# Eight-core audio block: token-major queries, one wide mask product per unit of scores, reordered exponentials, and a band product streamed twice

## The chip, the cores and the metric

One Trainium2 chip, all 8 NeuronCores (two dies of four). The batch of 32 sequences is split over the cores, four to a core, and no core talks to another. The time is the device time of the slowest core, in microseconds (us). 76.42 us is the median of three runs of the kernel before (76.24 to 76.47).

## The reference, cut to what matters

```python
y = swapaxes(x, 1, 2)                     # x: 32 x 256 x 256
for _ in range(2): y = low_pass_stride_2(y, h0)   # 8 taps: 256 -> 131 -> 69 tokens
h = swapaxes(y, 1, 2)                     # 32 x 69 x 256
q, k, v = split(layernorm(h) @ W.T + b)   # 16 heads of 16
wei = softmax(where(causal, q @ k.T / 4, -inf))
h = h + wei @ v
z = depthwise_conv3(bit_linear(layernorm(h), w1))  # 256 -> 1024
h = h + bit_linear(silu(z), w2)           # 1024 -> 256
```

`bit_linear` rounds each token's activations to 8 bits by the token's largest value and the weights to -1, 0 or 1 by their mean magnitude.

## The kernel before

Each engine has one program written out by hand, and semaphores order them. All of a core's four sequences (index j) have T = 69 tokens.

**Band product and tokens.** Both low-pass stages are folded into one 256 x 69 matrix. TensorE first runs eight products of 512 columns on ones (`keep_clock`, line 223: its result is never read), then builds the folded matrix from two banded matrices in `bank[7]` (line 390: four float32 products of 69 moving columns, each of which is two instructions in the trace), one more `keep_clock`, and after ScalarE has copied the matrix to `TT` (line 573) it applies it to the four sequences (`tokens`, line 229, 16 instructions of 256 columns). VectorE, GpSimd and ScalarE normalise the result, TensorE turns it (line 238) and projects it to q and k (`project`, line 247) and to v (`project_v`, line 255).

**Scores.** Attention runs in eight units (unit = sequence j, half m of the 16 heads). `fill` (VectorE for units 0 and 1, line 690; GpSimd for units 2 to 7, line 949) spreads q over `qblk`: 8 heads x 69 tokens = 552 columns, head outermost, each column holding q in its own head's 16 rows and zeros in the others. `scores` takes these in five chunks of 128 columns. Each chunk gets first a bfloat16 product of 69 columns that writes the causal mask (`rows` picks each row of scores its token, line 273), then the float32 product with k (line 275, two instructions of 69 columns, each after a load of 128 weight columns). The five chunks lie beside each other in one bank, 345 columns.

**Softmax.** VectorE takes each row's maximum (`largest`, line 696) and subtracts it (`shift`, line 704), TensorE turns the five chunks back (`turn_scores`, line 290) to 69 keys x 552, ScalarE takes the exponentials (`exponentials`, line 502) into `pT`, and TensorE multiplies by v head by head (`values`, line 303; head i reads `pT[:, unit % 2, i*T:(i+1)*T]`). A column of ones in v gives the sums. Then `keep_o` (ScalarE, line 510), `turn_o` (TensorE, line 315), `attended` (VectorE, lines 711 and 713) and `residual` (GpSimd, line 957).

**The order on TensorE** in this stage is scores(0), scores(1), projections of the second pair, v, turn_scores(0), then for n = 0 to 8: scores(n+2), turn_o where due, turn_scores(n+1), values(n). After values(1) stands `sum_weights` (line 382), which waits for three passes of ScalarE over the weights (`absolute`, line 559) that stand between the first exponentials: keep_v(0), absolute(0), exponentials(0), absolute(1), exponentials(1), absolute(2). Later ScalarE's queue has keep_v(1), sign_weights(0,1), exponentials(5), sign_weights(1,0), exponentials(6), keep_o(2), exponentials(7).

**Feed-forward.** Eight blocks of 128 hidden channels for each pair of sequences, TensorE to ScalarE and VectorE for the three-tap convolution, GpSimd for one of the taps, a running maximum on VectorE (line 787), rounding, second product (line 373). TensorE has spare time here and fills it with `keep_clock`.

Of the kernel before, what the change touches and what calls it, by code (L numbers as in the profile page):

```python
# [20 lines left out]
HT = NH // NT  # L21
# [3 lines left out]
FLAT = HT * T  # L25
QC = -(-FLAT // P)
# [6 lines left out]
IDENT, HEADS, BQK = 0, P, P + HT  # L33
CW, CB = BQK + 4, BQK + 4 + FK * 3
EARLY = CB + FK
CAUSAL, BV = 0, T
LATE = BV + C

# [14 lines left out]

def build(nc, x, bands, early, late, wqkT, wvT, w1T, w2T, out):
    with ExitStack() as ctx:
        def sb(name, shape, dt=F32):
            return ctx.enter_context(nc.sbuf_tensor(name, shape, dt))

        def sem(name):
            return ctx.enter_context(nc.semaphore(name))  # L60
# [8 lines left out]
        big = sb("big", [P, LATE])  # L69
        idf = small[:, IDENT:IDENT + P]  # L70
# [4 lines left out]
        w2q = sb("w2q", [P, FK, C], BF16)  # L75
        rows = sb("rows", [T, QC * P + T], BF16)
        causal = sb("causal", [T, T], BF16)
        ones = sb("ones", [P, P])
# [12 lines left out]
        yb = sb("yb", [T, B, C])  # L91
# [15 lines left out]
        pT = sb("pT", [T, 2, FLAT])  # L107
# [36 lines left out]
        c_taps, c_early, c_late = sem("c_taps"), sem("c_early"), sem("c_late")  # L144
        c_wqk, c_wv, c_w1, c_w2 = sem("c_wqk"), sem("c_wv"), sem("c_w1"), sem("c_w2")
# [31 lines left out]
        def tok(j):  # L177
            return slice(j * T, (j + 1) * T)
# [40 lines left out]
        def _(pe):  # L219
            def keep_clock(n, at):  # L220

                for _ in range(n):
                    pe.matmul(bank[at], idle[:].broadcast_to((P, P)), idle[:].broadcast_to((P, 512)), start=True, stop=True, skip_group_check=True)  # L223
# [34 lines left out]
            def scores(unit):  # L258

                j, m = of(unit)  # L260
                if unit < 2:
                    pe.wait_ge(k_kept, m + 1)
                    pe.wait_ge(y_bias, unit + 1)
                else:
                    pe.wait_ge(s_sub, unit - 1)

                if unit < BY_DVE:
                    pe.wait_ge(q_dve, unit + 1)
                else:
                    pe.wait_ge(q_pool, unit - BY_DVE + 1)  # L270
                bk = bank[2 + unit % 2]
                for c in range(QC):
                    pe.matmul(bk[:, c * T:(c + 1) * T], rows[:, c * P:(c + 1) * P], causal[:], start=c == 0, stop=False,  # L273
                              skip_group_check=True)
                    mm = pe.matmul(bk[:, c * T:(c + 1) * T], qblk[:, m, j, c * P:(c + 1) * P], k[:, m, tok(j)],  # L275
                                   start=False, stop=c == QC - 1, skip_group_check=True)
                mm.then_inc(s_pe, 1)
# [110 lines left out]
            for c in range(2):  # L388
                for b in range(2):
                    mm = pe.matmul(bank[7][:, c * T:(c + 1) * T], f1[:, b, c:N:2], f2[:, b], start=b == 0, stop=b == 1)  # L390
            mm.then_inc(TT_pe, 1)
# [15 lines left out]
            turn_xn(3)  # L407
            pe.wait_ge(c_cast, 3)
            scores(0)
# [51 lines left out]
            spread_scale(0)  # L461
            keep_clock(6, 0)
            turn_max(1)
# [9 lines left out]
        def _(act):  # L473
# [23 lines left out]
            def exponentials(unit):  # L497

                act.wait_ge(t_pe, unit + 1)
                if unit >= 2:  # L500
                    act.wait_ge(oT_pe, unit - 1)
                act.activation(pT[:, unit % 2], pair[2 + unit % 2][0:T].rearrange("p a n -> p (a n)")[:, 0:FLAT],  # L502
                               ACT.Exp).then_inc(p_done, 1)

# [63 lines left out]

            act.dma_start(small[:], early).then_inc(c_early, 16)
            act.wait_ge(c_fill, 2)  # L570
            act.activation(unused[:], ones[0:1, 0:1], ACT.Exp)
            act.wait_ge(TT_pe, 1)
            act.copy(TT[:], bank[7][:, 0:2 * T].rearrange("p (c t) -> p c t", t=T)).then_inc(TT_done, 1)
            act.wait_ge(c_early, 16)
# [82 lines left out]
        def _(dve):  # L657
# [23 lines left out]
            def add_bias(j, n):  # L681

                dve.wait_ge(xn_done, n)
                dve.tensor_tensor(yb[:, j], bank[j][0:T, 0:C], big[0:T, BV:BV + C], ALU.add).then_inc(y_bias, 1)

            def fill(unit):

                j, m = of(unit)
                dve.wait_ge(q_kept, 2 * (j // 2) + m + 1)
                dve.tensor_tensor(qblk[:, m, j, 0:FLAT].rearrange("p (h t) -> p h t", t=T), q[:, m, tok(j)].unsqueeze(1).broadcast_to((P, HT, T)),  # L690
                                  small[:, HEADS:HEADS + HT].unsqueeze(2).broadcast_to((P, HT, T)), ALU.mult).then_inc(q_dve, 1)

# [125 lines left out]
            def result(j):  # L818
# [7 lines left out]

            dve.wait_ge(c_early, 16)
            dve.tensor_copy(rows[:, 0:9 * T].rearrange("p (n t) -> p n t", t=T),
                            idf[0:T, 0:T].unsqueeze(1).broadcast_to((T, 9, T))).then_inc(c_cast, 1)
            dve.tensor_copy(rows[:, 9 * T:10 * T], idf[0:T, 0:T]).then_inc(c_cast, 1)  # L830
            first_stats(0)
# [85 lines left out]
        def _(pool):  # L917
# [109 lines left out]
```

## Time and profile before

| | |
|---|---|
| median of three runs | 76.42 us (76.24 to 76.47) |
| the profiled execution's own time | 76.21 us |
| span from first to last instruction, slowest core (core 7) | 74.3 us |
| spans of cores 0 to 7 | 74.1, 72.2, 72.7, 74.3, 72.9, 72.9, 72.2, 74.3 us |
| busy on core 7: TensorE, weight loads | 64.6 us (87%), 48.7 us (66%) |
| busy on core 7: VectorE, ScalarE, GpSimd | 52.0 us (70%), 36.9 us (50%), 25.2 us (34%) |
| mask products, line 273 | 40 instructions, 198 ns each |
| score products, line 275 | 80 instructions, 288 ns each |
| exponentials, line 502 | 8 instructions, 623 ns each |

A row of the timeline gives start and length in us, engine, line, operation, the program's names out<-in, shapes and count; in brackets the idle time before it and what ended it. A start in these rows is given from the span's start. The length of a matmul holds its way through the array, so two neighbours overlap: what a stream of them costs is read from the starts. The column of the granted clock reads 1.00 nearly everywhere; whether TensorE runs at 1.2 or at 2.4 GHz is read from how far equal products stand apart. All rows are of core 7 unless the line above them says otherwise.

### The profile page before, as it was taken

To read this page: it belongs to the slowest core of one execution; us is meant where nothing else is said; L and a number is where in the kernel's file an instruction comes from. 1 tells how busy PE (TensorE), PEld (TensorE's weight loads), DVE (VectorE), ACT (ScalarE), POOL (GpSimd) and SP (SyncE) were. 2 spreads that over 40 slices of the span, in tenths; PEclk is the share of its full clock that TensorE was granted. 3 is DMA by queue.
4 is the path that set the end of the run, shared out by engine and by line. 5 is a ranking of instruction groups with operands and counts; after the bars stand their busy time and mean duration, and the time that the engine had idled before them with its cause. 6 is when DMAs were issued, how large, how long until landed. Compare 5 with 4: busy or idle time off the path is not lost.

```text
span 74.3 us, 1492 instructions; the slowest of 8 cores (72.2 to 74.3 us)
## 1 busy us (share of the span) xinstructions
PE 64.6 (87%) x542; PEld 48.7 (66%) x542; DVE 52.0 (70%) x150; ACT 36.9 (50%) x83; POOL 25.2 (34%) x40
## 2 busy tenths in 40 slices
PE   4999999899999999999999999959889989278620
PEld 2375564999978889889678667827677663165500
DVE  1040367699900557889997599999997999999740
ACT  3401007950629972553099637987869873204000
POOL 7800046294597000302032035143222225902500
PEclk9999999999999999999999999999999999999999
DMA  1799999994000000000000000000000000000033
GB/s 11 228 190 206 275 310 344 349 304 135 10 0 0 0 0 9 0 0 4 0 0 9 0 0 4 0 0 0 0 9 0 0 0 0 0 0 0 1 75 76
DMA packets 3137, 4.74 MB, mean 64 GB/s; under 512 B 229, under 2 KB 2041, under 8 KB 3131
## 3 DMA queue, kind: packets, MB, share of 16 engines
q1 hardware_dynamic: 2892, 4.49, 21.6%
q10 hardware_dynamic: 239, 0.16, 0.9%
q8 instruction: 4, 0.07, 0.3%
q14 instruction: 2, 0.02, 0.1%
HBM read 4.37 MB, written 0.28 MB: 63 GB/s over the span
## 4 chain that ended last, share of the span: by engine, by line
PE 58%; DVE 29%; issue 4%; ACT 3%; POOL 1%; DVEq 1%
PE pair L275 14%; PE pair L223 7%; PE pair L229 7%; PE pair L247 5%; PE pair L290 5%; PE pair L255 5%; DVE sl L773 4%; PE pair L345 3%; DVE hq L816 3%; PE pair L303 3%; PE pair L273 3%; DVE sl L777 2%; PE pair L390 2%; DVE sl L787 2%; DVE u L809 2%
## 5 line engine op out<-in xcount | busy, mean ns | idle before, releaser
L223 PE MATMUL pair<-idle 128*128 128x512 bf16 x44 | 15.7, 432 | 0.9 <-DVE idle L824 0.9
L275 PE MATMUL pair<-k,qblk 128*128 128x69 f32 x80 | 12.3, 288 | 0.0
L345 PE MATMUL pair<-xdT,w 128*128 128x138 f32 x64 | 10.8, 291 | 1.8 <-DVE sl L777 0.9
L345 PEld LDWEIGHTS pair<-xdT,w 128*128 128x128 f32 x64 | 9.3, 190 | 4.0 <-DVE sl L777 2.3
L275 PEld LDWEIGHTS pair<-k,qblk 128*128 128x128 f32 x80 | 11.6, 192 | 0.0
L949 POOL TENSOR_TENSOR qblk<-q,small 128x552 f32<-128x552 f32 x6 | 7.5, 1274 | 3.2 <-ACT q L489 3.2
L696 DVE TENSOR_REDUCE mx<-pair 128x5 f32<-128x345 f32 x8 | 4.1, 510 | 5.8 <-PE pair L275 5.8
L528 ACT ACTIVATE sl<-pair,small,taps_w 128x138 f32<-128x138 f32 x16 | 7.1, 461 | 1.6 <-PE pair L345 1.6
L273 PE MATMUL pair<-causal,rows 69*128 69x69 bf16 x40 | 7.9, 198 | 0.0
L957 POOL TENSOR_TENSOR h<-att,yb 69x256 f32<-69x256 f32 x4 | 2.9, 723 | 13.3 <-DVE att L713 13.2
L223 PEld LDWEIGHTS pair<-idle 128*128 128x128 bf16 x44 | 4.6, 109 | 3.9 <-issue 1.7
L502 ACT ACTIVATE pT<-pair 69x552 f32<-69x552 f32 x8 | 5.0, 623 | 4.3 <-PE pair L290 4.3
L290 PE MATMUL pair<-small,sc 128*69 128x128 f32 (+1 forms) x40 | 6.3, 270 | 0.2 <-DVE sc L704 0.2
L290 PEld LDWEIGHTS pair<-small,sc 128*69 128x69 f32 (+1 forms) x40 | 4.6, 140 | 2.0 <-issue 1.3
L273 PEld LDWEIGHTS pair<-causal,rows 69*128 69x128 bf16 x40 | 5.6, 141 | 0.4
L773 DVE SCALAR_TENSOR_TENSOR sl<-pair,taps_w,sl 128x136 f32<-128x136 f32 x16 | 5.2, 350 | 0.8 <-ACT tap L537 0.8
L929 POOL TENSOR_TENSOR sl<-sl,tap 128x136 f32<-128x136 f32 x7 | 3.2, 451 | 7.4 <-DVE sl L773 7.4
L373 PE MATMUL pair<-w2q,hq 128*69 128x256 bf16 x32 | 4.4, 276 | 1.0 <-DVE hq L816 0.9
L229 PE MATMUL pair<-xin,TT 128*69 128x256 f32 x16 | 5.1, 489 | 0.0
L921 POOL TENSOR_TENSOR h_rs<-h_ve,half 69x1 f32<-69x1 f32 x4 | 2.2, 544 | 7.7 <-DVE h_ve L665 7.7
L921 POOL TENSOR_TENSOR y_rs<-y_ve,half 69x1 f32<-69x1 f32 x4 | 2.2, 547 | 7.4 <-DVE y_ve L665 7.4
L477 ACT ACTIVATE xn<-pair,y_sh,y_rs 69x256 f32<-69x256 f32 x4 | 2.1, 561 | 4.8 <-DVE y_sh L679 4.8
(92 smaller groups left out, 123.3 us busy)
## 6 DMA issues: line engine op xcount, KB each, us to landing
xin<-in_x SPq DMA_DIRECT2D x4, 256.0 KB, 5.3
w<-in_w1T SPq DMA_DIRECT2D x1, 1024.0 KB, 11.3
w<-in_w2T SPq DMA_DIRECT2D x1, 1024.0 KB, 14.1
wqk<-in_wqkT SPq DMA_DIRECT2D x1, 512.0 KB, 7.9
wv<-in_wvT SPq DMA_DIRECT2D x1, 256.0 KB, 9.2
fb<-in_bands SPq DMA_DIRECT2D x1, 181.5 KB
big<-in_late SPq DMA_DIRECT2D x1, 162.5 KB, 8.0
out<-res SPq DMA_DIRECT2D x1, 128.0 KB
```

The lines of the kernel that those rows point to most:

```text
L223: pe.matmul(bank[at], idle[:].broadcast_to((P, P)), idle[:].broadcast_to((P, 512)), start=True, stop=True, skip_group_check=True)
L229: mm = pe.matmul(bank[j][0:T, 0:C], TT[:, c], xin[:, j, c], start=c == 0, stop=c == 1)
L273: pe.matmul(bk[:, c * T:(c + 1) * T], rows[:, c * P:(c + 1) * P], causal[:], start=c == 0, stop=False, skip_group_check=True)
L275: mm = pe.matmul(bk[:, c * T:(c + 1) * T], qblk[:, m, j, c * P:(c + 1) * P], k[:, m, tok(j)], start=False, stop=c == QC - 1, skip_group_ch ...
L290: mm = pe.transpose(flat[0:T, c * P:c * P + n], sc[0:n, unit % 2, c], idf[0:n, 0:n])
L345: mm = pe.matmul(bank[FFN_BANKS[n % len(FFN_BANKS)]][:, 0:width(g)], w1[:, c, m * P:(m + 1) * P], xdT[:, c, toks(g)], start=c == 0, stop=c ...
L373: mm = pe.matmul(bank[OUT_BANKS[j]][0:T, 0:C], hq[:, m, tok(j)], w2q[:, m], start=m == 0, stop=m == FK - 1)
L502: act.activation(pT[:, unit % 2], pair[2 + unit % 2][0:T].rearrange("p a n -> p (a n)")[:, 0:FLAT], ACT.Exp).then_inc(p_done, 1)
L528: act.activation(sl[:, SLOTS[g][m], toks(g)], bank[FFN_BANKS[n % len(FFN_BANKS)]][:, 0:width(g)], ACT.Identity, bias=small[:, CB + m:CB + ...
L773: dve.scalar_tensor_tensor(out=c[:, :, 1:T], in0=h[:, :, 0:T - 1], scalar=taps_w[:, 3 * m:3 * m + 1], in1=c[:, :, 1:T], op0=ALU.mult, op1= ...
L921: pool.tensor_tensor(rs[:, j:j + 1], ve[:, j:j + 1], half[:, j:j + 1], ALU.pow).then_inc(done, 1)
L949: pool.tensor_tensor(qblk[:, m, j, 0:FLAT].rearrange("p (h t) -> p h t", t=T), q[:, m, tok(j)].unsqueeze(1).broadcast_to((P, HT, T)), smal ...
```

## The change

- `qblk` and so the rows of the scores are laid out with the head innermost (token, head) in place of (head, token). A chunk of 128 rows is then 16 tokens x 8 heads.
- The mask: one product per unit, 345 columns, 16 rows deep: `masks_bf[:, 0:128]` repeats each of 16 tokens over 8 heads, the rest holds the mask of all five chunks. It comes from a new input of 16 x 473 float32 (30 KB), loaded through ScalarE's queue and cast by VectorE; the former casts `rows` (two) and `causal` are gone, and `late` shrinks from 325 to 256 columns.
- ScalarE reads the turned scores in order and writes the exponentials in (head, token) order, so that neighbours in the input go 69 elements apart in `pT`.
- The band product streams its 69 columns twice (138 moving columns), and the copy to `TT` takes the first half.
- Ten `keep_clock` products in place of six after `spread_scale(0)`.

```diff
-                for c in range(QC):
-                    pe.matmul(bk[:, c * T:(c + 1) * T], rows[:, c * P:(c + 1) * P], causal[:], start=c == 0, stop=False,
-                              skip_group_check=True)
+                pe.matmul(bk[:, 0:QC * T], masks_bf[:, 0:P], masks_bf[:, P:], start=True, stop=False, skip_group_check=True)
+                for c in range(QC):
                     mm = pe.matmul(bk[:, c * T:(c + 1) * T], qblk[:, m, j, c * P:(c + 1) * P], k[:, m, tok(j)],
                                    start=False, stop=c == QC - 1, skip_group_check=True)
...
-                    mm = pe.matmul(bank[7][:, c * T:(c + 1) * T], f1[:, b, c:N:2], f2[:, b], start=b == 0, stop=b == 1)
+                    mm = pe.matmul(bank[7][:, c * 2 * T:(c + 1) * 2 * T], f1[:, b, c:N:2], f2[:, b].unsqueeze(1).broadcast_to((HALF1, 2, T)),
+                                   start=b == 0, stop=b == 1)
...
-            pe.wait_ge(c_cast, 3)
+            pe.wait_ge(c_cast, 1)
...
-            keep_clock(6, 0)
+            keep_clock(10, 0)
...
-                act.activation(pT[:, unit % 2], pair[2 + unit % 2][0:T].rearrange("p a n -> p (a n)")[:, 0:FLAT],
-                               ACT.Exp).then_inc(p_done, 1)
+                act.activation(pT[:, unit % 2].rearrange("p (h t) -> p t h", t=T),
+                               pair[2 + unit % 2][0:T].rearrange("p a n -> p (a n)")[:, 0:FLAT].rearrange("p (t h) -> p t h", h=HT), ACT.Exp).then_inc(p_done, 1)
...
+            act.dma_start(masks_in[:], masks).then_inc(c_masks, 16)
...
-                dve.tensor_tensor(qblk[:, m, j, 0:FLAT].rearrange("p (h t) -> p h t", t=T), q[:, m, tok(j)].unsqueeze(1).broadcast_to((P, HT, T)),
-                                  small[:, HEADS:HEADS + HT].unsqueeze(2).broadcast_to((P, HT, T)), ALU.mult).then_inc(q_dve, 1)
+                dve.tensor_tensor(qblk[:, m, j, 0:FLAT].rearrange("p (t h) -> p t h", h=HT), q[:, m, tok(j)].unsqueeze(2).broadcast_to((P, T, HT)),
+                                  small[:, HEADS:HEADS + HT].unsqueeze(1).broadcast_to((P, T, HT)), ALU.mult).then_inc(q_dve, 1)
...
-            dve.wait_ge(c_early, 16)
-            dve.tensor_copy(rows[:, 0:9 * T].rearrange("p (n t) -> p n t", t=T),
-                            idf[0:T, 0:T].unsqueeze(1).broadcast_to((T, 9, T))).then_inc(c_cast, 1)
-            dve.tensor_copy(rows[:, 9 * T:10 * T], idf[0:T, 0:T]).then_inc(c_cast, 1)
+            dve.wait_ge(c_masks, 16)
+            dve.tensor_copy(masks_bf[:], masks_in[:]).then_inc(c_cast, 1)
...
-            dve.tensor_copy(causal[:], big[0:T, CAUSAL:CAUSAL + T]).then_inc(c_cast, 1)
```

GpSimd's `fill` changes as VectorE's does.

## Rows read from the trace of the kernel before

**Rows 1.** The page: the chain that ended last, shares by engine.
```profile
PE 58%; DVE 29%; issue 4%; ACT 3%; POOL 1%; DVEq 1%
```
**Rows 2.** All cores: span and mean granted clock.
```profile
core 6: 72.2 us, clock 1.000
core 7: 74.3 us, clock 1.000
```
**Rows 3.** Timeline of TensorE's products on core 7, start.
```profile
0.94 3.60 PE L223 MATMUL pair<-idle 128*128 128x512 bf16 x8 [0.94 <-DVE idle L824]
4.32 1.81 PE L390 MATMUL pair<-fb 66*128 66x69 f32 x8
5.93 0.63 PE L223 MATMUL pair<-idle 128*128 128x512 bf16 x1
6.50 5.13 PE L229 MATMUL pair<-xin,TT 128*69 128x256 f32 x16
11.47 0.60 PE L223 MATMUL pair<-idle 128*128 128x512 bf16 x2
```
**Rows 4.** The same on core 6.
```profile
4.32 1.05 PE L390 MATMUL pair<-fb 66*128 66x69 f32 x8
5.21 0.38 PE L223 MATMUL pair<-idle 128*128 128x512 bf16 x1
...
9.38 0.60 PE L223 MATMUL pair<-idle 128*128 128x512 bf16 x2
```
**Rows 5.** Timeline of TensorE's products, one unit of scores (unit 3).
```profile
25.15 0.20 PE L273 MATMUL pair<-causal,rows 69*128 69x69 bf16 x1
25.19 0.42 PE L275 MATMUL pair<-k,qblk 128*128 128x69 f32 x2
...
26.59 0.78 PE L290 MATMUL pair<-small,sc 128*69 128x128 f32 x5
```
**Rows 6.** Timeline of ScalarE, 6 to 42 us.
```profile
6.18 0.28 ACT L573 COPY TT<-pair 128x138 f32<-128x138 f32 x1 [3.50 <-PE pair L390]
...
23.72 0.61 ACT L502 ACTIVATE pT<-pair 69x552 f32<-69x552 f32 x1
24.23 1.05 ACT L559 ACTIVATE wabs<-w 128x1024 f32<-128x1024 f32 x1
...
26.73 0.20 ACT L559 ACTIVATION_READ_ACCUMULATOR wabs<-w 128x1 f32 x1
...
39.24 1.14 ACT L567 ACTIVATE w2q<-w,magic 128x1024 bf16<-128x1024 f32 x1
40.56 0.63 ACT L502 ACTIVATE pT<-pair 69x552 f32<-69x552 f32 x1 [0.18 <-PE pair L290]
41.09 0.38 ACT L510 COPY oT<-pair 128x276 f32<-128x276 f32 x1
```
**Rows 7.** Timeline of TensorE's products that wait for ScalarE.
```profile
27.68 0.38 PE L382 MATMUL pair<-wsum,ones 128*128 128x4 f32 x2
...
41.83 0.66 PE L315 MATMUL pair<-small,oT 128*69 128x128 f32 x4
```
**Rows 8.** Timeline of VectorE: a fill, the last maximum of scores, two running maxima.
```profile
15.34 1.31 DVE L690 TENSOR_TENSOR qblk<-q,small 128x552 f32<-128x552 f32 x1
...
39.94 0.52 DVE L696 TENSOR_REDUCE mx<-pair 128x5 f32<-128x345 f32 x1 [0.34 <-PE pair L275]
...
57.01 1.40 DVE L787 TENSOR_REDUCE amx<-sl 128x138 f32<-128x690 f32 x1
...
63.24 0.61 DVE L787 TENSOR_REDUCE sl<-sl 128x138 f32<-128x414 f32 x1
```
**Rows 9.** Timeline of GpSimd: fills of units 2 and 3, first residual.
```profile
14.47 3.15 POOL L949 TENSOR_TENSOR qblk<-q,small 128x552 f32<-128x552 f32 x2 [1.35 <-ACT q L489]
...
30.77 0.73 POOL L957 TENSOR_TENSOR h<-att,yb 69x256 f32<-69x256 f32 x1 [7.01 <-DVE att L713]
```
**Rows 10.** Timeline of TensorE's products: late in the feed-forward.
```profile
64.64 0.44 PE L355 MATMUL pair<-small,amx 128*69 128x128 f32 x2 [1.65 <-DVE amx L787]
```

More of the change, by code:

```diff
@@ L35 @@
 EARLY = CB + FK
-CAUSAL, BV = 0, T
-LATE = BV + C
+TB = P // HT
 TAP1, TAP2, PADDED = 2 * L1, HALF1 - 1, 4 * L1
@@ L51, with build @@
 SLOTS = ((0, 1, 2, 3, 5, 6, 7, 8), (0, 1, 2, 3, 5, 6, 8, 9))
-def build(nc, x, bands, early, late, wqkT, wvT, w1T, w2T, out):
+def build(nc, x, bands, early, late, masks, wqkT, wvT, w1T, w2T, out):
     with ExitStack() as ctx:
@@ L68, in build @@
         small = sb("small", [P, EARLY])
-        big = sb("big", [P, LATE])
+        big = sb("big", [P, C])
         idf = small[:, IDENT:IDENT + P]
@@ L75, in build @@
         w2q = sb("w2q", [P, FK, C], BF16)
-        rows = sb("rows", [T, QC * P + T], BF16)
-        causal = sb("causal", [T, T], BF16)
+        masks_in = sb("masks_in", [TB, P + QC * T])
+        masks_bf = sb("masks_bf", [TB, P + QC * T], BF16)
         ones = sb("ones", [P, P])
@@ L141, in build @@
         bank = [pair[i // 2][:, i % 2] for i in range(8)]
-        c_taps, c_early, c_late = sem("c_taps"), sem("c_early"), sem("c_late")
+        c_taps, c_early, c_late, c_masks = sem("c_taps"), sem("c_early"), sem("c_late"), sem("c_masks")
         c_wqk, c_wv, c_w1, c_w2 = sem("c_wqk"), sem("c_wv"), sem("c_w1"), sem("c_w2")
@@ L572, in _ @@
             act.wait_ge(TT_pe, 1)
-            act.copy(TT[:], bank[7][:, 0:2 * T].rearrange("p (c t) -> p c t", t=T)).then_inc(TT_done, 1)
+            act.copy(TT[:], bank[7][:, 0:4 * T].rearrange("p (c t) -> p c t", t=2 * T)[:, :, 0:T]).then_inc(TT_done, 1)
             act.wait_ge(c_early, 16)
@@ L683, in add_bias @@
                 dve.wait_ge(xn_done, n)
-                dve.tensor_tensor(yb[:, j], bank[j][0:T, 0:C], big[0:T, BV:BV + C], ALU.add).then_inc(y_bias, 1)
+                dve.tensor_tensor(yb[:, j], bank[j][0:T, 0:C], big[0:T], ALU.add).then_inc(y_bias, 1)
             def fill(unit):
@@ L948, in fill @@
                 pool.wait_ge(q_kept, 2 * (j // 2) + m + 1)
-                pool.tensor_tensor(qblk[:, m, j, 0:FLAT].rearrange("p (h t) -> p h t", t=T), q[:, m, tok(j)].unsqueeze(1).broadcast_to((P, HT, T)),
-                                   small[:, HEADS:HEADS + HT].unsqueeze(2).broadcast_to((P, HT, T)), ALU.mult).then_inc(q_pool, 1)
+                pool.tensor_tensor(qblk[:, m, j, 0:FLAT].rearrange("p (t h) -> p t h", h=HT), q[:, m, tok(j)].unsqueeze(2).broadcast_to((P, T, HT)),
+                                   small[:, HEADS:HEADS + HT].unsqueeze(1).broadcast_to((P, T, HT)), ALU.mult).then_inc(q_pool, 1)
             def residual(j):
@@ L987, in shape_constants @@
     heads[np.arange(P), np.arange(P) // HS] = HS ** -0.5
-    causal = np.zeros((P, T), np.float32)
-    causal[:T] = np.where(np.arange(T)[None, :] > np.arange(T)[:, None], np.float32(-1e30), np.float32(0))
-    return np.eye(P, dtype=np.float32), heads, causal
+    token = np.arange(QC)[None, :] * TB + np.arange(TB)[:, None]
+    causal = np.where(np.arange(T) > token[:, :, None], np.float32(-1e30), np.float32(0)).reshape(TB, QC * T)
+    block = np.repeat(np.eye(TB, dtype=np.float32), HT, 1)
+    return np.eye(P, dtype=np.float32), heads, np.concatenate([block, causal], 1)
 def kernel(x, L0_tok_h0, L0_attn_W, L0_attn_b, L0_ffn_w1, L0_ffn_conv_w, L0_ffn_conv_b, L0_ffn_w2):
@@ L996 @@
     from concourse.bass_utils import run_bass_kernel_spmd
-    ident, heads, causal = shape_constants()
+    ident, heads, masks = shape_constants()
     x, b, h0, wT = np.asarray(x), np.asarray(L0_attn_b), np.asarray(L0_tok_h0), np.asarray(L0_attn_W).T
@@ L1013 @@
         "early": np.concatenate([ident, heads, bqk, conv_w, conv_b], 1),
-        "late": np.concatenate([causal, np.broadcast_to(b[2 * C:], (P, C))], 1),
+        "late": np.broadcast_to(b[2 * C:], (P, C)),
+        "masks": masks,
         "wqkT": wT[:, :2 * C], "wvT": wT[:, 2 * C:],
```

## The prediction

> **What bounds the kernel now.** I read the chain of waits first: TensorE carries 58% of it, VectorE 29%, ScalarE 3% [rows 1]. In order of time it stays on TensorE without a gap up to 37 us and on VectorE from about 45 us. A cheaper stretch of TensorE before 37 us thus moves the end, until another queue fills the room.
>
> Then the spans of all cores, and here lies the larger matter: core 6 needs 72.2 us and core 7 74.3 us for the same program at the same granted clock column [rows 2]. The timelines of both show where. The product `tokens` (line 229, 16 instructions of 256 columns, each streaming twice, since the operands are float32) begins at 6.50 us on core 7 and is followed at 11.47 us: 4.97 us [rows 3]. At 2.4 GHz 16 x 512 columns take 3.41 us, with some ns each 3.46; at 1.2 GHz 6.83 us. So core 7 ran about 7 of the 16 at the lower level and its clock rose near 9.5 us. On core 6 the band product (line 390) already ran at the higher one: its eight instructions take 5.21 - 4.32 = 0.89 us against 5.93 - 4.32 = 1.61 us on core 7 [rows 3, 4]. After `tokens` both cores need the same: 74.3 - 11.47 = 62.8 and 72.2 - 9.38 = 62.8 us [rows 2 to 4]. The 2.1 us between the cores are all made before 12 us, and the time of the program is that of a core whose clock rose late.
>
> What did TensorE do before? Up to 4.3 us both ran unbroken products of 512 columns. On core 7 the band product then followed at the low clock, eight products of 2 x 69 columns: 115 ns of columns every 201 ns, the rest weight loads, and after one more product a wait for ScalarE's copy [rows 3, 6]. Only the unbroken `tokens` behind it brought the rise.
>
> **The change part by part.**
>
> *Band product.* 2 x 138 columns at 1.2 GHz are 230 ns for each instruction, more than the 201 ns between them now: 8 x 0.23 = 1.84 us, +0.23 us at the low level. At the high level 115 ns of columns against 111 ns apart now [rows 4]: 8 x 0.12, under +0.1 us. The copy reads as many elements as before. What it buys is that TensorE streams columns through the stretch in which core 7 had gaps, as it does in `tokens`, after which the clock rose. If it has risen by the start of `tokens` (6.50 + 0.23 = 6.73 us), that product ends at 6.73 + 3.46 = 10.19 us in place of 11.47: -1.28 us. The input isn't late for that: core 6 had all of it and was through at 9.38 us [rows 4]. Bounds: +0.23 us (the clock rises no earlier) and -1.28 us. I take -1.28: the band product was the only broken stretch between two unbroken ones. One doubt stays: it is 66 rows deep, `tokens` 128. The early cores lose 0.1 us and stay ahead of 10.19 us, so the slowest still decides.
>
> *Mask products.* A unit of scores takes 26.59 - 25.15 = 1.44 us: five times a mask product and two score products [rows 5]. The score products alone should stand 111 ns apart, as the eight of the band product at the high clock do, which have the same form but for their depth (a load of 128 float32 columns, 69 moving) [rows 4]: 10 x 0.111 = 1.11 us. The wide mask streams 345 columns in 0.144 us, under which the first load lies. Sum 1.26 us, -0.18 us a unit, -1.44 us over eight. Bounds: no gain (score products in today's rows stand about 128 ns apart, if one takes the mask product as only the 35 ns from 25.15 to 25.19: 0.144 + 1.28 = 1.42 us) and -0.24 us (nine loads, one stream of 60 ns: 1.20 us). I take 1.26, measured on the same shape.
>
> *Exponentials.* Input order stays, output neighbours are 69 elements apart. Now 0.61 to 0.63 us for 552 elements [rows 6]. Nothing on ScalarE writes so. The nearest rows are VectorE's running maxima, which read with gaps: 414 elements in 0.61 us, no dearer than 345 adjacent ones in 0.52, but 690 in 1.40 us [rows 8]. At 1.3 ns an element from 414 on, 690 would be 0.97 us; the excess is 0.43 us, 0.62 ns each, 0.34 us for 552. Taking the whole step, (1.40 - 0.61)/276 = 2.86 ns an element, against ScalarE's (1.05 - 0.61)/472 = 0.93 [rows 6], it is +1.06 us. Ends 0 and +1.06; I take +0.4, near the excess.
>
> The Trainium skill, page Vector Engine (DVE) Microarchitecture Reference, section Measured stream behaviour on trn2, speaks against this edit: a destination that hops at every element costs 1.71 ns per column where pairs of adjacent words cost 1.05. By its figures, an estimate, the exponentials would be 0.36 us dearer. No trace here shows a ScalarE write of that kind.
>
> *Where that lands.* ScalarE has two tight stretches. First: keep_v(0), absolute(0), exponentials(0), absolute(1), exponentials(1), absolute(2), ending 26.93 us, and `sum_weights` at 27.68 waits for it [rows 6, 7]. It starts 0.33 us earlier (units 0 and 1; a little is lost to the second fill, which ends at 16.65 us [rows 8]), gains 0.8 and ends at 27.40: `sum_weights` starts at 27.45, 0.23 us ahead of today where TensorE alone would give 0.7. Units 4 to 6 add 0.54: 0.77 ahead at 37 us. Second: sign_weights(0,1), exponentials(5), sign_weights(1,0), exponentials(6), keep_o(2), before turn_o(2). Exponentials(6) start at 40.56 - 0.18 (idle) - 0.77 + 0.4 = 40.01, keep_o(2) at 40.94 and it ends at 41.32; turn_o(2) at 41.38 against 41.83 [rows 6, 7]: 0.45 us ahead. Of 1.44 us on TensorE 0.45 reach the end, since VectorE's chain starts from turn_o(2).
>
> *The rest at nothing, and its price.* GpSimd's fills take 1.57 us each, six of them, with 7.01 us idle behind [rows 9]: they could grow by about 1.1 us each. VectorE's two fills write in order and already read one operand repeated; each 0.1 us more is 0.1 us on scores(0) or (1). The 30 KB transfer for the mask goes ahead of most weights, its cast is due only at 15 us and VectorE is free before 8; if it delays the band matrices by more than the 0.2 us from 4.32 to the end of the warm-up products, it costs that. The issue stands on ScalarE's queue before a 3.50 us idle [rows 6]. Four more `keep_clock` products are 0.87 us under a wait of 1.65 us [rows 10]; they hold the clock there and take nothing.
>
> Sum: 76.21 (the profiled execution) - 1.28 - 0.45 = 74.5 us. The profiled execution lies 0.2 us under the median, so I say 74.6.
>
> **Rivals.**
> - *Exponentials cost little (up to +0.2 us).* For it: the 414-element row [rows 8]. Both stretches of ScalarE fit, and TensorE's gain goes through until VectorE binds, which idles only 0.34 us before the last maximum [rows 8] and follows from unit 5 on: 6 x 0.18 + some of 0.34, 1.25 us. 76.4 - 1.28 - 1.25 = 73.9 us.
> - *The clock rises no earlier.* For it: the depth of 66 rows. 76.4 + 0.23 - 0.45 = 76.2 us at worst, 75.5 where it rises midway.
> - *The score products don't close up.* Unit 1.42 us: absolute(2) ends 0.8 later at 27.73, exponentials(6) 40.88, turn_o(2) 42.24, 0.41 late: 76.4 - 1.28 + 0.41 = 75.5 us. Against it: 0.89 us for eight on core 6.
> - *Slower: the scattered write takes +0.95 us or more.* `sum_weights` waits to 28.55, 0.87 late; at 37 us 0.33 late; two exponentials add 1.9, so turn_o(2) is 1.9 late: 76.4 - 1.28 + 1.9 = 77.0 us. It decides from +0.8 us. For it: 2.86 ns an element at the far end.
>
> **How the numbers follow.** Forecast 0.38 (own range 74.1 to 75.1), cheap exponentials 0.20, clock not earlier 0.16, no closing up 0.08, dear write 0.13, other (fills, transfer) 0.05. 73.6 to 76.2 leaves out the dear write and part of the others. 0.3% is 0.23 us, about what a measurement here can tell. Faster: 0.38 + 0.20 + 0.08 + 0.10 of the clock case + 0.02 = 0.78; same 0.07; slower 0.15.
>
> **What would show it.** Every core's `tokens` in 3.5 to 4 us from first start, ending by 10.3 us; spans of all cores within 1 us of each other; a unit of scores at 1.26 us, its score products 111 ns apart; exponentials near 1.0 us; `sum_weights` released by ScalarE; turn_o(2) 0.45 us ahead relative to the end of `tokens`. Wrong if a core still has 0.427 us between its `tokens` instructions after 7 us, or if exponentials stay at 0.62 or go over 1.4 us.

## The result: 1.2% slower where 2.4% faster was forecast

The kernel after takes 77.26 us (median of 4 runs, 77.05 to 77.68) against 76.44 us (76.24 to 76.50, 4 runs) on the same chip: ratio 1.0119, 95% interval 1.0072 to 1.0165. That is outside the range of 73.6 to 76.2 us. Its profiled execution took 77.05 us, with a span of 75.2 us on core 3, the slowest. Ratios with an interval, here and below, leave out executions that stand out as slow, such as those with a lower granted clock on some cores; medians are of all runs unless the text says otherwise.

The chain of waits by engine, against [rows 1]: TensorE and VectorE lost share, ScalarE more than doubled its own.

```profile
PE 55%; DVE 27%; ACT 7%; issue 6%; POOL 1%; DVEq 1%
```

The spans of the cores, against [rows 2]. Forecast were spans within 1 us of each other; cores 3 and 4 still need 75 us, the others 73.2 to 74.3. Core 0, at 74.3 us, had the high clock before `tokens`, but waited 1.42 us there for its input.

```profile
core 3: 75.2 us, clock 0.995
core 4: 75.1 us, clock 0.995
```

TensorE's products on core 3 (start, length, line, shapes, count, idle before). Lines have moved: `keep_clock` is L222, `tokens` L228, `turn_xn` L237, the mask L271, the score products L273, `turn_scores` L288, `values` L301, `turn_o` L313, `sum_weights` L380, the band product L388.

```profile
4.33 2.13 PE L388 MATMUL pair<-fb 66*128 66x138 f32 x8
6.25 0.63 PE L222 MATMUL pair<-idle 128*128 128x512 bf16 x1
6.82 4.99 PE L228 MATMUL pair<-xin,TT 128*69 128x256 f32 x16
11.65 0.60 PE L222 MATMUL pair<-idle 128*128 128x512 bf16 x2
...
15.33 0.41 PE L237 MATMUL pair<-small,xn 69*128 69x69 f32 x4
15.68 0.32 PE L271 MATMUL pair<-masks_bf 16*128 16x345 bf16 x1
15.93 1.33 PE L273 MATMUL pair<-k,qblk 128*128 128x69 f32 x10
17.19 0.32 PE L271 MATMUL pair<-masks_bf 16*128 16x345 bf16 x1
17.43 1.33 PE L273 MATMUL pair<-k,qblk 128*128 128x69 f32 x10
18.60 2.10 PE L246 MATMUL pair<-xT,wqk 128*128 128x138 f32 x16
...
22.98 0.32 PE L271 MATMUL pair<-masks_bf 16*128 16x345 bf16 x1
23.22 1.33 PE L273 MATMUL pair<-k,qblk 128*128 128x69 f32 x10
24.39 0.78 PE L288 MATMUL pair<-small,sc 128*69 128x128 f32 x5
25.30 0.45 PE L301 MATMUL pair<-pT,v 69*32 69x69 f32 x16
25.68 0.32 PE L271 MATMUL pair<-masks_bf 16*128 16x345 bf16 x1
...
28.22 0.36 PE L380 MATMUL pair<-wsum,ones 128*128 128x4 f32 x2
...
42.64 0.66 PE L313 MATMUL pair<-small,oT 128*69 128x128 f32 x4 [0.22 <-ACT oT L509]
```

The reader is to see four things. The band product takes 6.25 - 4.33 = 1.92 us, 240 ns for 2 x 138 columns: still the low clock. `tokens` takes 11.65 - 6.82 = 4.83 us, so the clock rose in the middle of it, near 9.6 us, as it did before (4.97 us from 6.50 on give 9.6 by the same reckoning [rows 3]). A unit of scores takes 24.39 - 22.98 = 1.41 us against 1.44 [rows 5]. The first score product begins 0.24 us after the mask product, whose 345 columns need 0.144; read one by one, the second begins 0.17 us after the first (23.22, 23.39, 23.50 us and so on), and the other eight stand 0.11 us apart. And `tokens` ends 0.18 us later than before, while the span behind it is 75.2 - 11.65 = 63.55 us against 62.83: 0.72 of the loss lies there.

ScalarE on core 3, against [rows 6]:

```profile
22.54 0.58 ACT L494 COPY v<-pair 69x512 f32<-69x512 f32 x1 [1.43 <-PE pair L254]
23.02 1.06 ACT L558 ACTIVATE wabs<-w 128x1024 f32<-128x1024 f32 x1
...
24.07 1.12 ACT L501 ACTIVATE pT<-pair 69x552 f32<-69x552 f32 x1
25.00 1.05 ACT L558 ACTIVATE wabs<-w 128x1024 f32<-128x1024 f32 x1
...
27.94 0.18 ACT L558 ACTIVATION_READ_ACCUMULATOR wabs<-w 128x1 f32 x1
...
39.28 1.13 ACT L501 ACTIVATE pT<-pair 69x552 f32<-69x552 f32 x1
40.21 1.11 ACT L566 ACTIVATE w2q<-w,magic 128x1024 bf16<-128x1024 f32 x1
41.22 1.14 ACT L501 ACTIVATE pT<-pair 69x552 f32<-69x552 f32 x1
42.15 0.44 ACT L509 COPY oT<-pair 128x276 f32<-128x276 f32 x1
```

An exponential takes 1.12 to 1.14 us in place of 0.61 to 0.63. Since neighbours overlap, what it costs the queue is read from the starts: 25.00 - 24.07 = 0.93 us against 24.23 - 23.72 = 0.51, thus +0.42 us. From 37.7 us on the chain runs through this queue, where before it ran through TensorE:

```profile
38.23 0.76 ACT w L566
...
39.28 1.13 ACT pT L501
40.41 0.70 ACT w2q L566
...
41.22 0.30 ACT pT L501
...
42.15 0.45 ACT oT L509
...
42.64 0.67 PE pair L313 x4
```

What was put at nothing stayed there. VectorE's second fill takes 1.34 us against 1.31 [rows 8], GpSimd's two 3.21 us against 3.15 [rows 9].

```profile
15.52 1.34 DVE L690 TENSOR_TENSOR qblk<-q,small 128x552 f32<-128x552 f32 x1
```

### The profile page after: what moved, and what is told of

It is laid out like the page before. It is cut to its first block, busy times and chain, and to the rows that moved or that the text cites. A ratio compares the mean times of both kernels' runs of the same rounds, so it can differ in the third digit from the quotient of the medians.

```text
span 75.2 us, 1436 instructions; the slowest of 8 cores (73.2 to 75.2 us)
## 1 busy us (share of the span) xinstructions
PE 66.0 (88%) x514; PEld 47.9 (64%) x514; DVE 51.3 (68%) x148; ACT 40.2 (53%) x83; POOL 25.9 (34%) x40
## 4 chain that ended last, share of the span: by engine, by line
PE 55%; DVE 27%; ACT 7%; issue 6%; POOL 1%; DVEq 1%
PE pair L273 12%; PE pair L222 7%; PE pair L228 7%; PE pair L246 5%; PE pair L254 5%; PE pair L288 4%; DVE sl L773 4%; PE pair L343 3%; DVE hq L816 3%; PE pair L388 3%; DVE sl L777 2%; PE pair L271 2%; PE pair L301 2%; PE pair L313 2%; DVE sl L787 2%
## 5 line engine op out<-in xcount | busy, mean ns | idle before, releaser
L222 PE MATMUL pair<-idle 128*128 128x512 bf16 x48 | 16.6, 428 | 0.9 <-DVE idle L824 0.9
L273 PE MATMUL pair<-k,qblk 128*128 128x69 f32 x80 | 10.7, 280 | 0.0
L501 ACT ACTIVATE pT<-pair 69x552 f32<-69x552 f32 x8 | 9.1, 1143 | 2.2 <-PE pair L288 2.2
L273 PEld LDWEIGHTS pair<-k,qblk 128*128 128x128 f32 x80 | 9.5, 191 | 1.3 <-issue 1.3
L222 PEld LDWEIGHTS pair<-idle 128*128 128x128 bf16 x48 | 4.9, 106 | 4.3 <-issue 1.7
L288 PE MATMUL pair<-small,sc 128*69 128x128 f32 (+1 forms) x40 | 6.3, 270 | 0.2 <-DVE sc L704 0.2
L288 PEld LDWEIGHTS pair<-small,sc 128*69 128x69 f32 (+1 forms) x40 | 4.6, 140 | 2.0 <-issue 1.3
L918 POOL TENSOR_TENSOR h_rs<-h_ve,half 69x1 f32<-69x1 f32 x4 | 2.7, 673 | 7.7 <-DVE h_ve L665 7.7
L228 PE MATMUL pair<-xin,TT 128*69 128x256 f32 x16 | 5.0, 480 | 0.0
L371 PEld LDWEIGHTS pair<-w2q,hq 128*69 128x69 bf16 x32 | 3.1, 112 | 2.1 <-DVE hq L816 1.6
L246 PE MATMUL pair<-xT,wqk 128*128 128x138 f32 x32 | 4.2, 285 | 0.2 <-ACT xT L481 0.2
```

Of the source, the lines that this page charges most:

```text
L228: mm = pe.matmul(bank[j][0:T, 0:C], TT[:, c], xin[:, j, c], start=c == 0, stop=c == 1)
L246: mm = pe.matmul(bank[(6, 7, 4, 5)[n]][:, 0:PW], wqk[:, c, at:at + P], xT[:, c, tokens], start=c == 0, stop=c == 1)
L288: mm = pe.transpose(flat[0:T, c * P:c * P + n], sc[0:n, unit % 2, c], idf[0:n, 0:n])
L371: mm = pe.matmul(bank[OUT_BANKS[j]][0:T, 0:C], hq[:, m, tok(j)], w2q[:, m], start=m == 0, stop=m == FK - 1)
L501: act.activation(pT[:, unit % 2].rearrange("p (h t) -> p t h", t=T), pair[2 + unit % 2][0:T].rearrange("p a n -> p (a n)")[:, 0:FLAT].rear ...
L918: pool.tensor_tensor(rs[:, j:j + 1], ve[:, j:j + 1], half[:, j:j + 1], ALU.pow).then_inc(done, 1)
```

## The experiments

"Late" is a core whose span is at least 1.2 us above the usual one of its kernel, as cores 0, 3 and 7 are before the change and 3 and 4 after it. "Rest" is the span less the end of `tokens`: 62.8 us before (63.1 on one core), 63.3 to 63.6 after. The two separate what happens before and behind 12 us. In the edits of the exponentials `scores` stands for the operand in PSUM, which the diff above writes out.

### First: one part at a time

**Scattered exponentials alone**, on the kernel before. The values are multiplied by exponentials of wrong places.

```diff
-act.activation(pT[:, unit % 2], scores, ACT.Exp)
+act.activation(pT[:, unit % 2].rearrange("p (h t) -> p t h", t=T), scores.rearrange("p (t h) -> p t h", h=HT), ACT.Exp)
```

> The kernel before with one edit: the exponentials are written 69 elements apart, as after (the queries keep their old layout, so the values are multiplied by exponentials of the wrong places). Theory A, the scattered write is what costs: the exponentials take 1.12 to 1.16 us in place of 0.62, keep_o(2) on ScalarE ends later, turn_o(2) starts about 0.5 to 0.8 us later counted from the end of tokens, and the time is 0.6 to 0.9 us above the kernel before (77.0 to 77.3). Rival, the loss comes from the mask product and the layout: exponentials dearer but hidden, time within 0.2 us of before.

77.07 us (77.06 to 77.08) against 76.50: ratio 1.0074 (1.0061 to 1.0087), rest 63.2 to 63.5 us. With the layout of the queries, the narrow masks and the fills all as before, this one edit makes +0.57 us, most of the loss behind 12 us. `turn_o(2)` comes 42.70 - 11.88 = 30.82 us after `tokens`, 0.46 later than before. The group of the exponentials (count | busy us, mean ns | idle before):

```profile
L502 ACT ACTIVATE pT<-pair 69x552 f32<-69x552 f32 x8 | 9.2, 1152 | 2.2 <-PE pair L290 2.2
```

Its `turn_o(2)` on core 2, the slowest:

```profile
42.70 0.66 PE L315 MATMUL pair<-small,oT 128*69 128x128 f32 x4 [0.21 <-ACT oT L510]
```

**Exponentials written in order, `values` reads every eighth** (on the kernel after).

```diff
-pT[:, unit % 2, i * T:(i + 1) * T]
+pT[:, unit % 2, i:FLAT:HT]
```

> The changed kernel, but ScalarE writes the exponentials in the order in which it reads them, and the values product reads its 69 moving columns 8 elements apart. Theory A: exponentials back at 0.62 us; if TensorE reads with gaps at no cost (values 0.38 us a unit), the time falls by 0.8 us or more below the changed kernel, to 76.0 to 76.5. Rival: TensorE pays for the gaps what ScalarE paid, values go from 0.38 to 0.7 us a unit or more, and nothing is won.

78.09 us (78.05 to 78.27), ratio 1.0212 (1.0197 to 1.0227). The exponentials are back at 623 ns, but `values` takes 0.63 us a unit in place of 25.68 - 25.30 = 0.38: TensorE pays for the gaps as it reads.

```profile
L301 PE MATMUL pair<-pT,v 69*32 69x69 f32 x128 | 5.5, 303 | 0.1
```

**Band product streamed once** (on the kernel after).

```diff
-mm = pe.matmul(bank[7][:, c * 2 * T:(c + 1) * 2 * T], f1[:, b, c:N:2], f2[:, b].unsqueeze(1).broadcast_to((HALF1, 2, T)), ...)
+mm = pe.matmul(bank[7][:, c * 2 * T:c * 2 * T + T], f1[:, b, c:N:2], f2[:, b], ...)
```

> The changed kernel with the band product streamed once. Theory B, the second stream brings no earlier rise of the clock on the late cores because the operand is 66 rows deep: the late cores' band product takes 1.61 us in place of 1.92, tokens starts at 6.5 in place of 6.8 us and the rise comes where it does today, time 0.1 to 0.3 us below the changed kernel. Rival, the second stream does help the cores between: more cores late, time 0.3 us or more above the changed kernel.

77.23 to 77.34 us in three runs, ratio 1.0098 (1.0080 to 1.0117); three more, at 81.8 to 85.0 us, are left out. The slowest core is late with one stream as with two; it ends `tokens` at 11.92 us.

**Band product 128 rows deep**, the matrices padded with zero rows (360 KB in place of 186).

```diff
-fb = sb("fb", [HALF1, BANDS])
+fb = sb("fb", [P, BANDS])
...
-broadcast_to((HALF1, 2, T))
+broadcast_to((P, 2, T))
```

> The changed kernel with the band matrices padded by zero rows from 66 to 128 (a transfer of 360 KB in place of 181), so that the doubled band product is 128 rows deep. Theory B: on no core does tokens stand 427 ns apart after 7 us, all cores end tokens by 10.5 us, and the time is 0.8 to 1.3 us below the changed kernel, less what the larger transfer delays (0.1 to 0.5 us). Rival, depth has no part in it: two to four cores of eight still rise at 9 us or later, and the time is that of the changed kernel or above.

No time to go by: 77.75 us in the profiled execution, 81.2 to 85.8 in the five others. The profile tells two things. Cores 1, 3, 5 and 6, whose band product started at 4.33 us, all had the high clock by the start of `tokens`. On the other four it started at up to 5.5 us, since the larger transfer landed after the warm-up products had ended, and on two of these (2 and 7) the clock rose late. So depth is not separated from the later start here.

### Second: depth, and each dear edit mended

**Kernel before, band twice, 128 deep**, zero rows written on the core, rows 64 and 65 by a second transfer.

```diff
-sp.dma_start(fb[:], bands).then_inc(c_taps, 16)
+sp.dma_start(fb[0:64], bands[0:64]).then_inc(c_taps, 16)
...
+dve.memset(fb[64:P], 0.0).then_inc(c_pad, 1)
...
+act.dma_start(fb[64:HALF1], bands[64:HALF1]).then_inc(c_taps, 16)
```

> The kernel before with the band product streamed twice and its matrices made 128 rows deep by zeros written on the core (rows 64 and 65 come with a second small transfer), so that the product starts at 4.3 us as before. Depth theory: the clock rises on every core before tokens or within its first two instructions, no core ends tokens after 10.6 us, time 0.8 to 1.3 us below the kernel before (75.2 to 75.7). Rival, the late rise has to do with the single waits around the band product and not with its depth: two or three cores still end tokens at 11.6 to 12.1 us, time 76.6 to 76.8.

78.05 us (77.25 to 79.98, 6 runs) against 76.52 (23 runs). The small transfer landed last: the band product started between 4.40 and 6.93 us. It tells of transfers, not of the clock.

**Kernel before, the eight warm-up products 66 rows deep** in place of 128.

```diff
-keep_clock(WARM, 6)
+shallow(WARM, 6)
...
+pe.matmul(bank[at], idle[0:HALF1].broadcast_to((HALF1, P)), idle[0:HALF1].broadcast_to((HALF1, 512)), start=True, stop=True)
```

> The kernel before with its eight warm-up products 66 rows deep in place of 128, as many columns. Depth theory: products of 66 rows raise the clock later than those of 128, so that no core has risen by the band product and most or all cores run tokens at 1.2 GHz for several instructions; time as before or 0.3 to 0.6 us above (76.5 to 77.1), the spans of all cores close together. Rival, depth doesn't matter: four or five cores of eight rise before 6 us as now.

77.33 us (77.28 to 78.13, 4 runs) against 76.52. In the profiled run `tokens` ends at 11.11 to 12.53 us on all eight cores, against 9.38 to 11.47 before. The columns, their number and their times are as before; only the rows differ. Core 3:

```profile
0.94 3.59 PE L228 MATMUL pair<-idle 66*128 66x512 bf16 x8 [0.94 <-DVE idle L829]
4.56 1.98 PE L395 MATMUL pair<-fb 66*128 66x69 f32 x8
...
12.53 0.60 PE L223 MATMUL pair<-idle 128*128 128x512 bf16 x2
```

**Mask product 128 rows deep** (on the kernel after), rows 16 to 127 zero: the same result.

```diff
-masks_bf = sb("masks_bf", [TB, P + QC * T], BF16)
+masks_bf = sb("masks_bf", [P, P + QC * T], BF16)
...
+dve.memset(masks_bf[:], 0.0).then_inc(c_cast, 1)
```

> The changed kernel with the operands of the wide mask product 128 rows deep (112 of them zero) in place of 16. Theory D, the load of the next weights isn't hidden under a product that uses only 16 rows: with 128 rows the first score product follows 0.147 us after the mask in place of 0.245, a unit takes 1.31 us, time 0.1 to 0.3 us below the changed kernel. Rival, the load isn't hidden under the wide product whatever its depth: 0.245 stays, time that of the changed kernel.

76.35 us (75.15 to 77.81, 10 runs) against 76.52, ratio 0.9972 (0.9880 to 1.0064), rest 62.3 to 62.5 us. With a product of the same 345 columns and the same length the first score product now starts after 0.16 us and the second 0.06 us behind it (23.27, 23.33, 23.44 us), the others 0.11 us apart as with 16 rows, and the unit takes 1.22 us. So the 0.19 us of a shallow mask stand all at the first two products:

```profile
23.11 0.32 PE L271 MATMUL pair<-masks_bf 128*128 128x345 bf16 x1
23.27 1.23 PE L273 MATMUL pair<-k,qblk 128*128 128x69 f32 x10
24.33 0.78 PE L288 MATMUL pair<-small,sc 128*69 128x128 f32 x5
```

**ScalarE gathers in PSUM, writes in order** (on the kernel after).

```diff
-act.activation(pT[:, unit % 2].rearrange("p (h t) -> p t h", t=T), scores.rearrange("p (t h) -> p t h", h=HT), ACT.Exp)
+act.activation(pT[:, unit % 2].rearrange("p (h t) -> p h t", t=T), scores.rearrange("p (t h) -> p h t", h=HT), ACT.Exp)
```

> The changed kernel with ScalarE walking in the order of its output: it reads the turned scores in PSUM 8 elements apart and writes them adjacent; same result. If the write with gaps alone is dear, the exponentials take 0.62 us and the time falls 0.8 us or more below the changed kernel, to 76.2 or 76.4. If a read from PSUM with gaps costs as much, 1.1 us and the time of the changed kernel.

76.94 us (76.64 to 78.43, 10 runs) against 76.52, rest 62.8 to 63.0. The gather costs nothing, 622 ns against 623 in order. But the time fell by 0.3 to 0.5 us below the kernel after and the rest by some 0.5, less than expected: the chain now runs through TensorE again (PE 59%, ACT 3%), and TensorE gained nothing from the wide mask. `turn_o(2)` comes 42.41 - 11.91 = 30.50 us after `tokens`, 0.14 later than before, and 0.13 of that is there at `sum_weights` (28.25 - 11.91 = 16.34 us against 16.21).

```profile
L501 ACT ACTIVATE pT<-pair 69x552 f32<-69x552 f32 x8 | 5.0, 622 | 4.3 <-PE pair L288 4.3
```

`turn_o(2)` on core 1:

```profile
42.41 0.66 PE L313 MATMUL pair<-small,oT 128*69 128x128 f32 x4
```

### Third: put together

**Deep mask and gather**, both edits above.

> The changed kernel with both mendings: mask operands 128 rows deep, and ScalarE reading with gaps and writing adjacent. If the exponentials and the shallow mask are all that took the gain away, a unit of scores takes 1.22 us, exponentials 0.62 us, and from the end of tokens to the end of the span 61.5 to 61.9 us (before 62.8, changed 63.5): time 75.2 to 75.8, below both kernels. Rival, VectorE's or another queue binds at once: 62.4 as with the deep mask alone.

75.13 us (73.76 to 75.28), against 76.53 before; rest 61.3 to 61.4 us. That is 2.1 below the rest of the kernel after, where the two alone gave 1.1 and 0.5. Each had the other as its bound: with the mask mended alone `turn_o(2)` still waits 0.42 us for ScalarE, with the exponentials mended alone the chain stays on TensorE. With both, `turn_o(2)` comes 40.69 - 11.80 = 28.89 us after `tokens`, 1.47 ahead of before. The one run of 73.76 had no late core.

**The same, band twice and 96 rows deep**, with the unused columns of the matrices cut so that the transfer is 250 KB.

```diff
-fb = sb("fb", [HALF1, BANDS])
+fb = sb("fb", [96, BANDS])
...
-BANDS = 704
+BANDS = 650
...
-broadcast_to((HALF1, 2, T))
+broadcast_to((96, 2, T))
```

> As g1, and the band matrices padded to 96 rows (250 KB in place of 186, unused columns cut), doubled band product 96 rows deep. Depth theory: fewer late cores than in g1, those whose band product starts at 4.4 us rise before tokens; time 0.3 to 1.2 us below g1. Rival: the larger transfer starts the band product after 4.8 us on several cores and eats it: time as g1 or above.

74.08 us (73.96 to 74.23, 5 runs), ratio 0.9681 (0.9656 to 0.9707): the best version, 3.2% below the kernel before and about 4% below the one after. No core is late in these five runs, all on one chip; spans 71.1 to 72.3 us. The slowest, core 3, waits 0.71 us in `tokens` for its input:

```profile
4.36 1.82 PE L388 MATMUL pair<-fb 96*128 96x138 f32 x8
...
6.54 1.08 PE L228 MATMUL pair<-xin,TT 128*69 128x256 f32 x4
8.34 2.81 PE L228 MATMUL pair<-xin,TT 128*69 128x256 f32 x12 [0.71 <-DMA xin<-in_x]
10.98 0.60 PE L222 MATMUL pair<-idle 128*128 128x512 bf16 x2
```

**Deep mask and gather, band once, 66 deep.**

> As g1 with the band product streamed once, 66 rows deep. If the second stream of a shallow product buys nothing, late cores end tokens at the same 11.4 to 12.1 us or a little earlier and the time is that of g1 or up to 0.3 us below; if it does help some cores, the time is 0.2 us or more above g1.

75.05 us (74.97 to 75.56), ratio 0.9825 (0.9794 to 0.9857): as with two streams of 66 rows (75.13).

**Kernel before, its forty masks 128 deep** in place of 69 (`rows` and `causal` on 128 partitions).

> The kernel before with its 40 small mask products 128 rows deep in place of 69 (zeros in the added rows), nothing else. If the load of the next weights hides only under a product of full depth, a unit takes 1.25 to 1.35 us in place of 1.44 and the time falls by 0.6 to 1.2 us; if 69 rows already hide it, 1.44 us stays and the time is that of the kernel before.

76.50 us (76.21 to 76.59, 10 runs), ratio 0.9995 (0.9971 to 1.0018); a unit stays at 1.43 to 1.44 us. So 69 rows already hide the load behind these small masks, and the 1.44 us before was not a matter of depth.

### Fourth: the two depths apart

**Kernel before, band 96 deep, twice** and **once**.

> The kernel before with the band product streamed twice and 96 rows deep, nothing else. If depth and full streaming together bring the rise ahead of tokens, no core runs more than two tokens instructions at 1.2 GHz, all end by 10.9 us, time 0.5 to 1.2 us below the kernel before. Rival, in the best kernel so far the late cores were missing by chance: two or three cores at 11.3 us or later, time as before or up to 0.3 us above.

> The kernel before with the band matrices 96 rows deep, streamed once. If depth alone does it, as h1 or 0.2 us better. If both are needed, some cores stay late (tokens ends at 11.3 us or later) and the time is that of the kernel before within 0.3 us.

Twice: 77.09, 76.02, 77.03, 75.78, 77.06, 76.94 us, median 76.99 against 76.59, where 0.5 to 1.2 below was expected. Each of the four long ones had one late core, the two short ones none. In the profiled run seven cores end `tokens` by 10.78 us, and one is late, core 4, whose matrices landed 0.77 us after the warm-up products had ended:

```profile
5.30 2.21 PE L390 MATMUL pair<-fb 96*128 96x138 f32 x8 [0.77 <-DMA fb<-in_bands]
...
7.88 4.38 PE L229 MATMUL pair<-xin,TT 128*69 128x256 f32 x16
12.10 0.60 PE L223 MATMUL pair<-idle 128*128 128x512 bf16 x2
```

Once: 76.82 us (76.37 to 86.67, 13 runs): no gain. Depth alone does not do it.

**Mask product 64 and 32 rows deep** (on the version with 128, operands cut to `masks_bf[0:64]` and `masks_bf[0:32]`).

> The changed kernel with the mask operands 64 rows deep. The kernel before hides the load under products of 69 rows, so I expect first score product 0.16 us after the mask and a unit of 1.22 us; if only full depth hides, 0.245 and 1.41 us.

> The changed kernel with the mask operands 32 rows deep. If what counts is that more than one group of 32 rows is in use, 0.245 us and 1.41 us a unit as with 16 rows; if 16 rows were below some other bound, 1.22 us.

77.21 and 77.17 us, one run each. Both behave as 16 rows do, against what I expected of 64. TensorE with 64 rows:

```profile
23.00 0.32 PE L271 MATMUL pair<-masks_bf 64*128 64x345 bf16 x1
23.25 1.33 PE L273 MATMUL pair<-k,qblk 128*128 128x69 f32 x10
24.42 0.78 PE L288 MATMUL pair<-small,sc 128*69 128x128 f32 x5
```

### Fifth: what the best version needs

**Six `keep_clock` in place of ten**, on the best version.

```diff
-keep_clock(10, 0)
+keep_clock(6, 0)
```

> The best kernel (deep mask, reading with gaps, band product twice and 96 rows deep) with six keep_clock products after spread_scale(0) as before. The ten stand under a wait, so their number should not move the slowest core: time within 0.2 us of 74.1. If they hold the clock on cores that set the time, 0.3 us or more above.

75.76 us (73.86 to 76.19, 6 runs), where 74.1 was expected. Most of it is not this edit, which stands near 58 us: five of the six runs had late cores, and the profiled slowest core got its matrices late (band product at 4.82 us, `tokens` end 12.22). These runs were on another chip than the 74.08 us, so up to 12 us this is the best version tried again, and there it did not keep every core early. But part of the 1.7 us is the edit's. On that core TensorE idles 1.65 us ahead of `turn_max` and the first eight output products then take 1.77 us; with ten, on the same core, it idles 0.77 us and they take 1.03.

```profile
63.89 0.44 PE L353 MATMUL pair<-small,amx 128*69 128x128 f32 x2 [1.65 <-DVE amx L787]
64.57 1.77 PE L371 MATMUL pair<-w2q,hq 128*69 128x256 bf16 x8 [0.25 <-DVE hq L816]
```

Rest is 61.46 to 61.68 us on the three cores that have such slow output products and 61.3 to 61.4 on the others, so on such cores the edit is worth 0.1 to 0.4 us.

**Band 96 deep, once**, on the best version.

> The best kernel with the band product 96 rows deep but streamed once. If both are needed, late cores come back (some 0.4 of them) and the time is 75.0, as with 66 rows streamed once; if depth alone would do, 73.9 to 74.1.

75.24 us (74.88 to 76.77), ratio 0.9822 (0.9781 to 0.9863), on the chip of the runs with six `keep_clock`. Late cores are more, five of eight in the profiled run, 17 of 48 against 6 of 48.

The late cores over the spans of all runs:

| band product | kernels | late cores |
|---|---|---|
| once, 66 rows | before (79 runs) | 257 of 632 (41%) |
| once, 66 rows | the two "band once" on the kernel after and on deep mask and gather | 43 of 96 (45%) |
| twice, 66 rows | after, deep mask, gather, both | 64 of 240 (27%) |
| once, 96 rows | on the kernel before | 43 of 104 (41%) |
| once, 96 rows | on the best version | 17 of 48 (35%) |
| twice, 96 rows | on the kernel before | 4 of 48 (8%) |
| twice, 96 rows | best version | 0 of 40 |
| twice, 96 rows | best version with six `keep_clock`, another chip | 6 of 48 (12%) |
| once, 66 rows, warm-ups 66 rows | on the kernel before, by its usual span | 28 of 32 (88%) |

## Why the prediction was wrong

**Band product: the step that failed most.** The sum had -1.28 us; measured is 11.65 - 11.47 = +0.18 on the slowest core. It was the named rival "the clock rises no earlier", and its doubt, the 66 rows, is borne out as half of the matter. The step assumed that gapless columns bring the rise; the columns did come (240 ns for 230 ns of them), but with 66 rows the second stream only lowered the share of late cores from 41 or 45% to 27%. Were cores independent, all eight would be early in 0.73 to the eighth power, 8% of runs; of the 30 runs of these kernels two had none late, the 73.76 us of one and the 75.15 of another among those above. With 96 rows and two streams 10 of 136 were late (7%), none of them in the best version's 40; with 96 rows and one stream 60 of 152 (39%). So neither half does it alone, and the two together make a late core rare, not impossible. The price at the low level, +0.3 us, was near the bound of +0.23. A second step would have cut the gain even with an early rise, "the input isn't late for that": it was read from core 6 alone. In the kernel before cores 2 and 5 wait 0.30 and 0.50 us for their input, in the kernel after four cores wait 0.16 to 1.42 us, and core 0 ends `tokens` at 10.83 us with an early clock, where 10.19 was forecast.

**Mask unit: the other step that failed.** 1.41 us in place of 1.26. The rival "the score products don't close up" gave the total (1.42) for the wrong reason: they do close up, from the second on they stand 0.11 us apart as forecast. What failed is "under which the first load lies": behind a mask of 16 rows the first product comes 0.10 us late and the second another 0.06. In units 0 and 1 that comes twice, as the mask product also starts 0.1 us late: from the start of `turn_xn` to the projection 18.60 - 15.33 = 3.27 us against 3.10 before, where 0.36 less was forecast. With 128 rows the unit is 1.22 us, better than forecast.

**Exponentials: right.** Forecast +0.4, measured +0.42 by the starts and +0.52 by the lengths. By itself the edit costs 0.57 us of the whole. The Trainium skill, page Vector Engine (DVE) Microarchitecture Reference, section Measured stream behaviour on trn2, has the 1.71 ns behind the prediction's estimate of 0.36 us for hops of 4 KiB; the hops here are of 69 words, and ScalarE's trace shows somewhat more, 0.42 to 0.52 us.

**Where it lands: the place right, the start wrong.** The sum put the first tight stretch of ScalarE at 21.86 to 27.40 us (5.54 long); it ran from 22.54 to 28.12 (5.58). The second was put at 4.89 us from keep_v(1) to the end of keep_o(2); it took 42.59 - 37.74 = 4.85. Both are of the forecast length and start late. Relative to the end of `tokens`, keep_v(1) starts at 37.74 - 11.65 = 26.09 us against 37.20 - 11.47 = 25.73: 0.36 later, where 0.77 earlier was forecast. The 1.13 between are the mask's: 0.59 up to `sum_weights` (28.22 - 11.65 against 27.68 - 11.47 is 0.36 later, where 0.23 earlier was forecast), of it 0.53 in units 0 and 1, and 0.54 in units 4 to 6. So turn_o(2) came 42.64 - 11.65 = 30.99 us after `tokens` against 30.36: 0.63 late instead of 0.45 ahead. Two experiments take the 0.63 apart: 0.46 late with the scattered exponentials alone, 0.14 late with the exponentials mended and the shallow mask kept. With both mended it is 1.47 ahead, the 1.44 that the sum gave to TensorE.

**The rest at nothing: right.** Fills, the transfer of the mask and the four `keep_clock` products added nothing; the latter earn 0.1 to 0.4 us on some cores.

Sum of the misses: 1.46 (clock) + 1.08 (turn_o) + 0.09 behind it = 2.63 us of span; the profiled executions say 77.05 - 74.5 = 2.55, the remainder being time outside the span. The price of the exponentials was covered by a gain of the mask's that didn't come, so what was to be a smaller gain became a loss. The rival "slower" with its 77.0 us is near the 77.26 by its number only: its +0.95 us an exponential did not come.

**Still open.** Why products of 16 to 64 rows don't hide the next load while 69 (in the small masks) and 128 do; how much of the 1.7 us between ten and six `keep_clock` is chance of the transfer and how much the chip. The best version itself was run on one chip only.

## What to carry to other kernels

Cost a narrow product by what it leaves uncovered, not only by its columns: a product of few rows streamed as long as a full one, yet the next weight load showed behind it, and padding it with zero rows made the unit 0.19 us shorter. When two queues lie close to each other, mend both before judging either: alone the edits took 1.1 and 0.5 us from the stretch behind `tokens`, together 2.1. And where eight cores race and the slowest counts, an edit that only lowers a core's chance of being late buys next to nothing; it has to bring it to nearly none, and that wants trying on more than one chip.

## What the runs showed of the hardware that was not expected

- **Rows made a difference to the clock here.** At the same columns, warm-up products of 66 rows in place of 128 left all eight cores of the profiled run at the low level through the whole band product and into `tokens`, which ended at 11.11 us at the earliest against 9.38.
- **A weight load of 128 float32 columns behind a product of 345 columns** is hidden with 128 rows (next product after 0.16 us); with 16, 32 or 64 rows the next product comes after 0.24 to 0.25 us, and the unit takes 1.41 to 1.42 us in place of 1.22. The Trainium skill, page TensorE: Matmul & The Clock Gate, section Step-by-step: what each phase is for, says of the timing of a load that the row count doesn't matter; here it is the rows of the product ahead of it that differ, and with them the start of the next product.
- **In three cases tried, gaps cost in SBUF and not in PSUM.** ScalarE writing 552 words 69 apart into SBUF takes 1.15 us against 0.62; TensorE reading 69 words 8 apart from SBUF takes 0.63 us for 16 products against 0.38; ScalarE reading 8 apart from PSUM stays at 0.62. The Trainium skill, page SBUF — State Buffer, section Specifications (TRN2), gives SBUF lines of 16 bytes, of which two accesses are wanted in each for full bandwidth; both SBUF cases agree with that.
- **The first transfer has little room.** With 250 KB in place of 186 the band product started at 4.33 us on most cores, but at 4.8 to 5.3 on some, where 186 KB never came later than 4.71; the early rise was then lost on some of these (core 4 above).
